# Where a block's later partial sums are added: TensorE's carry or VectorE's addition

**Profiler page.** One profiled execution on the slowest core, in us unless ns is written; L12 is line 12 of the kernel. 1 busy time (PEld: TensorE's weight loads), 2 busy tenths in 40 slices (PEclk: granted clock), 3 DMA queues, 4 the chain that ended last, 5 costly groups with the idle time before them and its releaser, 6 DMA issues. The chain is left out here.

```text
span 4489.3 us, 63104 instructions
## 1 busy us (share of the span) xinstructions
PE 3097.6 (69%) x15756; PEld 1866.3 (42%) x15756; DVE 3078.7 (69%) x5467; ACT 1521.8 (34%) x3196; POOL 3096.3 (69%) x3192
## 2 busy tenths in 40 slices
PE   4677777777777777777655556565557777768788
PEld 3344454454544445444434444344332223222233
DVE  6776776777767777777555555555548887768877
ACT  3432232332322322232432212122135555545543
POOL 0477777777777777777167777777757777777734
PEclk7898888888888888888777778777769999989999
DMA  2333332333333333333322222222235665546655
GB/s 56 125 101 88 94 102 86 96 96 90 100 92 90 103 95 87 94 100 91 101 85 75 73 65 79 69 74 71 67 108 165 167 167 163 158 124 171 168 138 154
DMA packets 321036, 474.49 MB, mean 106 GB/s; under 512 B 77804, under 2 KB 111853, under 8 KB 320670
## 3 DMA queue, kind: packets, MB, share of 16 engines
q1 hardware_dynamic: 217422, 366.95, 24.7%
q0 software_dynamic: 100352, 102.96, 12.2%
q10 hardware_dynamic: 2896, 0.59, 0.1%
HBM read 266.31 MB, written 203.92 MB: 105 GB/s over the span
## 5 line engine op out<-in xcount | busy, mean ns | idle before, releaser
L857 POOL DMA_INDIRECT frows<-messages,fidx x2352 | 2255.2, 959 | 828.6 <-issue 669.3
L938 PE MATMUL fps_b<-hot_key,hot_lo 128*128 128x343 f32 x3136 | 1260.2, 509 | 431.1 <-PEq L67 420.6
L999 DVE TENSOR_TENSOR strip<-strip,fps_b 128x343 f32 x1568 | 787.9, 502 | 551.2 <-DVEq L67 537.6
L872 ACT ACTIVATE turned<-fps_t 128x512 f32<-128x512 f32 (+1 forms) x754 | 431.8, 573 | 1776.5 <-ACTq L67 1774.5
L1254 POOL DMA_INDIRECT lrows<-messages,lidx x784 | 744.7, 950 | 282.0 <-issue 223.1
L928 PE MATMUL fps_sum<-hot,frows 128*64 128x80 f32 x4704 | 545.3, 299 | 538.1 <-PEq L67 538.1
L938 PEld LDWEIGHTS fps_b<-hot_key,hot_lo 128*128 128x128 f32 x3136 | 548.9, 209 | 762.4 <-issue 712.8
L928 PEld LDWEIGHTS fps_sum<-hot,frows 128*64 128x64 f32 x4704 | 516.4, 193 | 631.4 <-issue 631.4
L967 DVE TENSOR_SCALAR hot_key<-iota_f,edge 128x343 f32<-128x343 f32 x1574 | 757.8, 482 | 0.0
L922 PE MATMUL fps_t<-ident,strip 128*128 128x128 f32 x2842 | 478.0, 293 | 48.4 <-PEq L67 48.3
L1434 ACT ACTIVATE pos<-l_c,coeff 128x1024 f32<-128x1024 f32 (+2 forms) x325 | 340.4, 1047 | 476.8 <-PE l_c L1299 475.7
(11 more groups left out here) (214 smaller groups left out, 1779.4 us busy)
## 6 DMA issues: line engine op xcount, KB each, us to landing
adj<-turned SPq DMA_DIRECT2D x696, 256.0 KB
edge<-adj SPq DMA_DIRECT2D x199, 512.0 KB
frows<-messages,fidx POOLq DMA_INDIRECT x2352, 2.4
adj_x<-adj SPq DMA_DIRECT2D x65, 512.0 KB
messages<-msg SPq DMA_DIRECT2D x14, 1120.0 KB, 4.6
lrows<-messages,lidx POOLq DMA_INDIRECT x784
edge<-adj SPq DMA_DIRECT2D x18, 384.0 KB
edge<-adj SPq DMA_DIRECT2D x26, 256.0 KB
```

The source lines that it names most:

```text
L857: pool.indirect_dma_start(rows[:, q, k, :], None, tab_l[l].ap(), bass.IndirectOffsetOnAxis(ap=idx[:, q, k:k + 1], axis=0)).then_inc(s_got[ ...
L872: act.activation(turned[j][:, 0:(b - a) * P], ps_t[j][:, 0:(b - a) * P], ACT.Copy).then_inc(s_t_free, 1)
L938: pe.matmul(ps_b[n % KB][:, 0:NT * TWIN], hot_lo[:, s % 2, k, :], hot_key[:, n % KB, :], start=True, stop=True).then_inc(s_b, 1)
L999: dve.tensor_tensor(part, part, ps_b[n % KB][:, 0:NT * TWIN].rearrange("p (h w) -> p h w", w=TWIN), ALU.add).then_inc(v, 1)
```

**Old kernel.**

| | us |
|---|---|
| median of three runs | 4496.03 |
| lowest, highest | 4491.18, 4496.34 |
| the profiled execution's own time | 4490.9 |
| its span in the trace | 4489.3 |
| TensorE matmul busy | 3097.6 (69%) |
| VectorE busy | 3078.7 (69%) |
| GpSimd busy | 3096.3 (69%) |
| ScalarE busy | 1521.8 (34%) |

**Reference program.**

```python
Wh = h @ W + b                              # h: the normed result of layer one
row, col = edge_index                       # 200000 edges, sorted targets
sim = dot(Wh[row], Wh[col]) / max(|Wh[row]| * |Wh[col]|, EPS)
base = adj_v * softplus(deg_coeff[0] * deg_v + deg_coeff[1]) * (row != col)
prop_pos = segment_sum((base * relu(sim))[:, None] * Wh[col], row)
prop_neg = segment_sum((base * -relu(-sim))[:, None] * Wh[col], row)
out = scale * (coeff[0] * prop_pos + coeff[1] * prop_neg + coeff[2] * Wh)
x = layernorm(x + out)
```

**Patch.** For a later visit of a block that falls ahead of the last visits, VectorE adds the bank into `out_t` when the visit ends. ScalarE's copy of that visit and TensorE's carry at its start are gone, and its first product starts the bank anew. A first visit is copied out by ScalarE as before. A second semaphore counts the additions, and whoever waits for a bank waits for the one that applies.

```diff
+                def freed(eng, k):
+                    kind = carried(k)
+                    eng.wait_ge(s_o_add if kind else s_o_free, sum(carried(j) == kind for j in range(k + 1)))
+
                 def emptied(eng, k):
                     if k < first_visit:
-                        eng.wait_ge(s_o_free, k + 1)
+                        freed(eng, k)
...
-                            if carried(k):
-                                pe.wait_ge(s_o_free, again[k][-1] + 1)
-                                pe.matmul(bank(k)[:, 0:width(b)], ident[:, :], out_t[:, nodes(b)], start=True, stop=False, skip_group_check=True)
                         weighed(pe, u)
                         for h in range(m):
                             last = pe.matmul(bank(k)[h * F:(h + 1) * F, 0:width(b)], skip[:, tile + h, :], con[u % CB][:, h, 0:width(b)],
-                                             start=(u == lo and not carried(k)), stop=(u == hi), skip_group_check=True)
+                                             start=(u == lo), stop=(u == hi), skip_group_check=True)
...
-                                if u == us[-1] + LAG + 1 and k < first_visit:
+                                if u == us[-1] + LAG + 1 and k < first_visit and not carried(k):
                                     act.wait_ge(s_prod, us[-1] + 1)
                                     act.activation(out_t[:, nodes(b)], bank(k)[:, 0:width(b)], ACT.Copy).then_inc(s_o_free, 1)
...
                             u = event[1]
+                            for k, (b, us) in enumerate(visits):
+                                if u == us[-1] + LAG + 1 and k < first_visit and carried(k):
+                                    dve.wait_ge(s_prod, us[-1] + 1)
+                                    freed(dve, again[k][-1])
+                                    dve.tensor_tensor(out_t[:, nodes(b)], out_t[:, nodes(b)], bank(k)[:, 0:width(b)], ALU.add).then_inc(s_o_add, 1)
                             if u < len(units):
                                 blend(u)
```

More of the change, by code:

```diff
@@ L1186, in last_rows @@
                 s_hot, s_wm, s_agg, s_add, s_iota = (ls(n) for n in ("hot", "wm", "agg", "add", "iota"))
-                s_c, s_pos, s_blend, s_prod, s_o_free, s_rest = (ls(n) for n in ("c", "pos", "blend", "prod", "o_free", "rest"))
+                s_c, s_pos, s_blend, s_prod, s_o_free, s_o_add, s_rest = (ls(n) for n in ("c", "pos", "blend", "prod", "o_free", "o_add", "rest"))
                 s_con = [ls(f"con{k}") for k in range(2)]
@@ L1390, in _ @@
                             emptied(pe, first_visit + b)
-                            pe.wait_ge(s_o_free, first_visit)
+                            pe.wait_ge(s_o_free, sum(not carried(k) for k in range(first_visit)))
+                            pe.wait_ge(s_o_add, sum(carried(k) for k in range(first_visit)))
                             pe.wait_ge(s_uk, HB[NC])
@@ L1624, in _ @@
                     link(dve.scalar_tensor_tensor(flags[0:1, 1:2], ps_h[0:1, 0:1], 1.0, flags[0:1, 0:1], ALU.mult, ALU.add))
-                    dve.wait_ge(s_o_free, first_visit)
+                    dve.wait_ge(s_o_free, sum(not carried(k) for k in range(first_visit)))
         def turn_in():
```

**Predicted.** The prediction took GpSimd's gather to pace much of the last stage, with at most some 17 us to win; later release and earlier hand-overs nearly cancel, giving 4495 us, no measurable change, range 4480 to 4510 us.

**Outcome.** Run time went up by 0.57%.

The changed kernel takes 4519.45 us (median of five runs, 4512.78 to 4523.75) against 4496.03 us before: a ratio of 1.0057, 95% interval 1.0042 to 1.0073. By the medians it is slower by 23.4 us, by the ratio by about 26 us. The profiled execution took 4523.75 us, its span is 4522.1 us.

What follows compares the result with a forecast made beforehand.

Steps and rivals of the forecast that it cites:

- the release moves to a later time: Last stage: the single bank, freed by ScalarE's early copy before, now waits for VectorE's addition behind its newest unit's multiplication.
- one hand-over: Last stage: VectorE's multiplication ends at 4131.41 us; next product near 4132.2 us, against 4131.7 us behind the carry.
- nearly cancel: Bank hand-overs: half a microsecond later in the one shown, about a microsecond earlier where the carry waited for ScalarE's copy.
- The credit on the other side: Where the carry waited for ScalarE's copy (49.0 us over 28 records, 1.75 us each), about a microsecond earlier.
- the hand-overs near the end: End of the last stage: only these hand-overs can count, about nine by their mean spacing over 658 us.
- VectorE's added work: Last stage: one addition from the bank per later visit, about 0.69 us each, 21 us in all over 30 visits.
- The carry's removal: TensorE, last stage: loses a two-pass carry per later visit, about 1.1 us where undisturbed, at 30 visits.
- The strongest way to a slower time: VectorE paces, most visits lose 0.85 us, 30 hand-overs block the gather's buffers: +14 us, 4510 us; slower: chance 0.25.

**Why the prediction was wrong.**

The forecast was 4495 us, no measurable change, in a range of 4480 to 4510 us; the kernel took 4519.45 us, 1.0057 times the time before. The main cause is the late release of the one bank. VectorE's addition of a finished visit stands in its order behind the blend and the weighting of a newer unit, and TensorE, which needs the bank for the next visit, waited 77.1 us on it over 24 hand-overs of the bank, where it had waited 17.1 us over 9 for ScalarE's copy. With the addition moved one unit ahead in VectorE's order and nothing else changed, the wait was 5.6 us and the time 4491.84 us, 0.1% above the kernel before; with VectorE copying the bank out late and the carry kept (TensorE's product that brings a block's earlier sum back into the bank), the time was 4534.64 us, 1.0% above it.

- **That the release moves to a later time was seen; its size was the step that failed.** The forecast read one hand-over, found the next product half a microsecond later, and set against it a microsecond gained wherever TensorE had waited for ScalarE's copy, so that the two "nearly cancel". Measured, TensorE waited 3.2 us on average (77.1 us over 24), up to 6.52 us. That one hand-over had VectorE's weighting end only 0.7 us behind TensorE's cosines. Elsewhere a row sum and the next row's comparison (0.22 and 1.31 us, ahead of a wait of 3.70 us), or a chunk's finishing steps, each 0.2 to 0.5 us, stand between as well, and the bank waited for all of them. VectorE serves its instructions in order in the timelines here; the Trainium skill, PSUM — Partial Sum Buffer, section Engine vs sequencer instructions, calls the queues of ScalarE and VectorE strict FIFO, and the rows of the changed kernel agree: the addition at 3849.00 us follows eight finishing steps that it did not need.
- **The credit on the other side was counted too large.** The 49.0 us over 28 records of waiting for ScalarE's copy were a sum over weight loads (31.9 us) and matmuls (17.1 us) of the same stalls. For TensorE's matmuls only 17.1 us were there to win, in 9 hand-overs.
- **That mainly the hand-overs near the end count held; that the earlier ones count for nothing did not.** The forecast took the gather to pace most of the stage, and counted about nine hand-overs near its end, a number that none of its rows gives. The 39th of the 56 row sums, near 4000 us, came 20.9 us behind its last gather before and 20.7 us after, so up to there the gather hid most of the loss: ScalarE's waits for landed rows fell from 45.1 us to 8.6 us. What came through is 9.5 us, by which the stretch of the gathers grew (991.3 to 1000.8 us). Three gathers between 3725 and 3819 us waited 1.94 to 3.24 us, where before none from 3620 us on waited over 0.3 us; that fits buffers that came free later. Behind the 39th row the lag grew, to 50.7 us at the last row sum in place of 28.2 us. The nine waits for VectorE's addition from 4100 us on sum to 26.6 us, near the 22.5 us lost there: the number of late hand-overs was about right, their price of next to nothing was not.
- **VectorE's added work was sized rightly and carries a smaller part.** An addition took 677 ns (0.69 us forecast), 20.3 us in all. Thirty additions of 727 ns that nobody waited for, put into the kernel before, cost 0.23% (0.09 to 0.37%), about 10 us.
- **The carry's removal is worth something, but it is not free gain.** Under the late release its presence made the difference between 1.0098 and 1.0057 of the time before, about 18 us. With ScalarE freeing the bank into a buffer and VectorE adding from there, the time was 1.0005 of before. That fits VectorE's additions taking back what TensorE saves, but no run removes the carry without adding work to VectorE. With the addition early, VectorE waited 64.1 us for ScalarE's blend input between 3620 and 4400 us, against 113.1 us before, and 31.4 us for products, and TensorE waited longer for VectorE's weighting at its cosines (98.1 us over the whole stage, 80.0 us before). So VectorE has less slack; that it sets the pace was not shown.
- **The strongest way to a slower time was named, and under-weighted.** The forecast gave 4510 us for VectorE pacing at 0.85 us per visit with the gather blocked. Thirty visits at that price would be 25.5 us, of which it counted 14 us without saying why. The direction and the blocked gather were right; what the hand-overs lost was TensorE's waiting, not VectorE's time.

The granted clock of TensorE was lower as well: 0.94 before and 0.89 after in the stretch from 3620 to 4277 us, in the view by stretches (us, then busy us of each engine with instructions, the granted clock, DMA share, GB/s), the kernel before first:

```profile
3620.00:4277.00 657.00, 502.21 (x2546) 191.94 (x2546) 493.10 (x537) 336.01 (x795) 496.94 (x526) 0.94 0.57 156
```

```profile
3620.00:4277.00 657.00, 478.92 (x2408) 182.38 (x2408) 492.17 (x537) 313.07 (x745) 491.39 (x521) 0.89 0.56 153
```

With VectorE copying the bank out late it was 0.91 there, and 0.92 to 0.93 in the three runs that release the bank early (the addition one unit earlier, the additions that nobody waited for, ScalarE freeing the bank). Behind a wait of 6.52 us a unit's four product records took 1.97 us, where they take 1.08 us in most places, close to the ratio of the clock's two levels, 1.2 and 2.4 GHz. The Trainium skill, TensorE: Matmul & The Clock Gate, section What's actually happening, says that the slower level is the default and that activity releases it. The trace agrees in part: behind the 24 waits the products took 1.93 to 1.98 us eleven times, the five longest waits among them, but 1.08 to 1.18 us ten times, and behind waits of 3.70 us both occur. In the changed kernel the largest groups of products and cosines took 248.1 and 387.5 us in place of 234.3 and 373.2 us for the same instructions, 28 us of busy time against the 37 us that the carries had taken; with the addition one unit earlier they took 235.8 and 375.1 us. With the late copies, where the waits are as long in sum (76.8 us), they took 242.3 and 380.1 us, so waits of that sum do not fix the clock's share. How much of it lies on the path that sets the end, apart from the waits themselves, was not measured by itself.

**What to carry to other kernels.**

When the emptying of a PSUM bank moves to another engine, price the place in that engine's order and not only the instruction: what stands ahead of it in program order is added to the time for which the bank is held. With a single bank, put the emptying ahead of newer work, as early as its data can be there; here that one move was worth about 0.5% of the kernel, and brought it back to the time before, not below. And when a view lists waits of weight loads and matmuls side by side, take the matmuls' alone, since both count the same stall (here 31.9 and 17.1 us, of which 17.1 us could be won).

**What the runs showed of the hardware.**

Reading a PSUM bank of 512 fp32 columns cost VectorE the same whether it copied the bank (680 ns) or added it to a sum in SBUF (677 ns). ScalarE's copy of the same bank took 578 ns. A carry of two passes took TensorE 1.12 to 1.13 us in most places of the kernel before, and 2.07 us behind a wait of 7.23 us. In the kernel with late copies one took 1.12 us and another 2.08 us, both behind a wait of 3.70 us. So a TensorE instruction here can cost nearly double by the clock that it meets, and the wait just ahead of it does not settle which.
